# Embedding stage of a language-model block: the second row tile is normalised on ScalarE as scale and shift

## The edit

VectorE normalises only the first row tile, as (h - mean) * rstd. For the second it computes one column, shift = -mean * rstd, and ScalarE computes h * rstd + shift, between its query copies and its chunk copy. The high-part cast and the reuse of h0 and rstd wait for both halves.

```diff
+        shift = m.sb("shift", [P, 2], F32)
+        shift_done, second_done = m.sem("shift_done"), m.sem("second_done")
...
             def quantised_rows(i):
...
                     need(dve, xn_done, i.times(1, -1))
+                    need(dve, second_done, i.times(1, -1))
...
             def inverse_deviations(t):
...
                     dve.wait_ge(std_done, t.times(1, 1))
+                    need(dve, second_done, t.times(1, -1))
...
             def normalised_rows(t):
...
                     need(dve, lo_done, t.times(1, -2))
-                    for s in range(STEPS):
-                        last = nc.vector.tensor_scalar(xn[:, t.slot(3), s, :], h0[:, a, s, :], mv[:, a, s, 0:1], rstd[:, a, s:s + 1],
-                                                       ALU.subtract, ALU.mult)
-                    last.then_inc(xn_done, 1)
+                    need(dve, second_done, t.times(1, -1))
+                    nc.vector.scalar_tensor_tensor(out=shift[:, a:a + 1], in0=mv[:, a, 1, 0:1], scalar=-1.0, in1=rstd[:, a, 1:2],
+                                                   op0=ALU.mult, op1=ALU.mult).then_inc(shift_done, 1)
+                    nc.vector.tensor_scalar(xn[:, t.slot(3), 0, :], h0[:, a, 0, :], mv[:, a, 0, 0:1], rstd[:, a, 0:1],
+                                            ALU.subtract, ALU.mult).then_inc(xn_done, 1)
...
+            def second_half(t):
+                if t.live(NB):
+                    a = t.slot(2)
+                    act.wait_ge(shift_done, t.times(1, 1))
+                    need(act, lo_done, t.times(1, -2))
+                    nc.scalar.activation(xn[:, t.slot(3), 1, :], h0[:, a, 1, :], ACT.Identity, bias=shift[:, a:a + 1],
+                                         scale=rstd[:, a, 1:2]).then_inc(second_done, 1)
+
             def split(t):
...
                     act.wait_ge(xn_done, t.times(1, 1))
+                    act.wait_ge(second_done, t.times(1, 1))
...
                 deviations(i.back(1))
                 split(i.back(2))
                 keep_queries(i.back(5))
+                second_half(i.back(1))
                 keep_chunks(i.back(3))
                 keep_values(i.back(5))
                 keep_squares(i.back(6))
```

## What the kernel has to compute

```python
def _layernorm(x, axis=-1, eps=1e-05):
    m = jnp.mean(x, axis=axis, keepdims=True)
    v = jnp.var(x, axis=axis, keepdims=True)
    return (x - m) / jnp.sqrt(v + eps)

w = jnp.round(jnp.clip(weight / weight_scale, -127, 127))
h = jnp.take(w, x, axis=0) * weight_scale              # x: (64, 256) ids, h: (64, 256, 192)
h = h + attn(_layernorm(h), W_qkv, W_out, b_out)       # 12 heads, -distance of queries as logits
h = h + ffn(_layernorm(h), ...)                        # 16 experts and a shared one
```

## The kernel as it stood

| | before |
|---|---|
| time, median of 3 (lowest to highest) | 2630.08 us (2625.35 to 2630.27) |
| the profiled execution: time, span | 2632.82 us, 2631.1 us |
| TensorE busy, whole span | 2408.3 us (92%) |
| VectorE busy | 1973.4 us (75%) |
| ScalarE busy | 1451.4 us (55%) |
| from 100 to 200 us (embedding): TensorE, VectorE, ScalarE, GpSimd busy | 94.04, 97.14, 78.92, 80.15 us |
| granted TensorE clock there | 0.98 |

### One profiled run, no edit

One profiled execution on the slowest core, in us unless ns is written; L12 is line 12 of the kernel. 1 busy time (PEld: TensorE's weight loads), 2 busy tenths in 40 slices (PEclk: granted clock), 3 DMA queues, 4 the chain that ended last, 5 costly groups with the idle time before them and its releaser, 6 DMA issues. The chain is left out here.

```text
span 2631.1 us, 69253 instructions
## 1 busy us (share of the span) xinstructions
PE 2408.3 (92%) x27356; PEld 1968.6 (75%) x27356; DVE 1973.4 (75%) x4291; ACT 1451.4 (55%) x1844; POOL 1398.7 (53%) x1605
## 2 busy tenths in 40 slices
PE   5999699999999867999966999999999999999997
PEld 4777366666666646888854888888888888888886
DVE  7999799999999844788854666666666666666664
ACT  5777589999999933333332444444444444444442
POOL 7877046767677780111123555555555555555553
PEclk9999699999999988999987999999999999999999
DMA  5776666766776527223333555554455555544542
GB/s 164 212 211 203 136 144 162 166 162 165 162 168 159 134 90 242 72 81 101 84 88 86 105 100 105 100 105 91 82 99 106 99 106 99 104 92 82 99 73 33
DMA packets 358884, 320.77 MB, mean 122 GB/s; under 512 B 159008, under 2 KB 331424, under 8 KB 358560
## 3 DMA queue, kind: packets, MB, share of 16 engines
q1 hardware_dynamic: 303264, 247.09, 36.4%
q0 software_dynamic: 55296, 69.25, 16.2%
HBM read 185.61 MB, written 105.38 MB: 111 GB/s over the span
## 5 line engine op out<-in xcount | busy, mean ns | idle before, releaser
L955 PE MATMUL experts_gu_ps<-experts_chunks,weights_wgu 128*128 128x256 f16 x6144 | 703.7, 273 | 10.3 <-DMA experts_chunks<-experts_rows 8.9
L955 PEld LDWEIGHTS experts_gu_ps<-experts_chunks,weights_wgu 128*128 128x128 f16 x6144 | 598.8, 98 | 76.6 <-DMA experts_chunks<-experts_rows 9.0
L994 ACT ACTIVATE experts_silu<-experts_gu_ps 128x512 f32<-128x512 f32 x384 | 208.4, 595 | 663.7 <-PE experts_gu_ps L960 663.7
L1628 POOL DMA_INDIRECT out<-experts_y,experts_ids x256 | 407.8, 1593 | 261.4 <-DVE experts_y L1729 202.9
L1008 DVE SCALAR_TENSOR_TENSOR experts_h<-experts_gu_ps,experts_silu 128x512 f32<-128x512 f32 x384 | 247.4, 686 | 373.9 <-PE experts_gu_ps L960 294.1
L1616 POOL DMA_INDIRECT experts_rows<-packs,experts_ids x256 | 251.3, 982 | 321.8 <-DVE experts_ids L1711 255.2
L976 PE MATMUL experts_y_ps<-weights_wd,experts_h_hi 128*128 128x192 f16 x3072 | 396.3, 246 | 0.6 <-DVE experts_h_lo L1015 0.6
L797 DVE TENSOR_SCALAR att_dist<-att_d_ps 128x512 f32<-128x512 f32 x576 | 376.6, 679 | 25.2 <-PE att_d_ps L688 12.9
L976 PE MATMUL experts_y_ps<-weights_wd,experts_h_lo 128*128 128x192 f16 x1536 | 377.7, 246 | 0.0
L1015 DVE TENSOR_TENSOR experts_h_lo<-experts_h,experts_h_hi 128x512 f16<-128x512 f32 x384 | 265.8, 692 | 42.6 <-DVE experts_h_lo L1015 0.5
L976 PEld LDWEIGHTS experts_y_ps<-weights_wd,experts_h_hi 128*128 128x128 f16 x3072 | 269.4, 98 | 18.0 <-issue 14.6
(11 more groups left out here) (215 smaller groups left out, 4542.3 us busy)
## 6 DMA issues: line engine op xcount, KB each, us to landing
stacks_moving<-stack SPq DMA_DIRECT2D x128, 192.0 KB
stacks_fixed<-stack SPq DMA_DIRECT2D x256, 96.0 KB
packs<-att_xpack SPq DMA_DIRECT2D x64, 224.0 KB, 3.0
gates_pack<-packs SPq DMA_DIRECT2D x32, 448.0 KB, 4.7
values<-emb_vals SPq DMA_DIRECT2D x64, 204.0 KB, 3.2
att_vals<-values SPq DMA_DIRECT2D x64, 204.0 KB, 3.9
h<-emb_h SPq DMA_DIRECT2D x64, 192.0 KB
stack<-emb_q_parts SPq DMA_DIRECT2D x64, 192.0 KB
```

Source lines behind the costliest of these rows:

```text
L955: pe.matmul(self.gu_ps[v][:, half, j, :], w[v][j][:, s, cols], chunks[v][:, x, tokens], start=j == 0 and c == 0, stop=False, skip_group_ch ...
L994: self.nc.scalar.activation(self.silu[:, u % 2], self.gu_ps[u % 2][:, :, 0, :], ACT.Silu, scale=1.0 / SPLIT).then_inc(self.silu_done, 1)
L1628: nc.gpsimd.indirect_dma_start(out=out_dram, in_=y[:, a, s, :], in_offset=None, compute_op=ALU.add, out_offset=bass.IndirectOffsetOnAxis(a ...
```

## Timing with the edit

The kernel now needs 0.59% more time.

The changed kernel takes 2645.96 us (median of 4 runs, 2643.38 to 2647.45), the kernel before 2630.18 us beside it (2625.35 to 2631.99). The ratio is 1.0059, with a 95% interval of 1.0047 to 1.0071: slower by 12 to 19 us.

A forecast was written before the change was run, and what follows sets the result against it. VectorE paced the embedding stage before; after the change ScalarE's loop would, at 3.90 us a step. 0.30 us of activation less 0.22 us of slack adds 0.08 us, times some 62 steps 5 us: 2635 us, range 2627 to 2643.

The forecast's parts named there:

- Which loop sets the step: Embedding stage: ScalarE's loop through squares copy and VectorE's moments has 0.22 us slack, then sets the step at 3.90 us.
- the slot of the new activation: ScalarE, embedding stage, between query copies and chunk copy: 0.30 us estimated, 0.25 to 0.36 us as range.
- What VectorE saves: Embedding stage: one normalisation less (0.39 us), a one-column product more (some 0.1 us); alone about 0.27 us saved a step.
- The other side: Embedding stage: squares copy not late, TensorE stops the gain near 3.6 us, some 14 us less, 2616 us; faster: chance 0.12.

## Review

### Why the prediction saw the direction and missed the size

The kernel was forecast at 2635 us, 2627 to 2643, and took 2645.96 us. The forecast loss was 5 us, the measured one 15.8 us.

**Main cause of the measured outcome.** In the changed kernel a step of the embedding stage is set by a loop: ScalarE's way from its square root to its squares copy, then VectorE's squares' rest and moments, then ScalarE's next square root. The new activation was put ahead of the squares copy and lengthens the loop by its slot (start to start of the next) of 0.44 us, of which 0.22 us of slack took half. The step went from 3.82 to 4.04 us, 0.22 x 62 = 14 us of the 15.8; the other 2 us are not accounted for. With the activation moved behind the squares copy alone, and all else as changed, the kernel took 2622.57 us, 23 us less than the changed one and 0.26% less than the one before (interval 0.16 to 0.35%).

**Which loop sets the step: right.** The prediction named this loop and its slack: before the change the squares copy ended 0.26 us before VectorE took up the squares' rest, less a handover of 0.04 us. The trace after has the handover at 0.04 us and ends the loop at the same two waits. Two rivals fell. TensorE's wait for the chunk copy had grown from 0.15 to 0.59 us a step, but with the activation behind the chunk copy it was 0.15 us again and the step stayed 4.04 us (that kernel took 2641.13 us). The load on ScalarE as such doesn't cost anything, as the 2622.57 us show.

**The step that failed: the slot of the new activation.** It was taken as 0.30 us, between the 0.20 us of the two-column square root and the 0.40 us of the 384-column cast, with 0.36 us as the upper end. It measured 0.44 us (length 0.54 us). The same sum with it, 3.82 - 0.22 + 0.44, gives 4.04 us, the measured step, and 14 us for the kernel. The interpolation went by the number of columns and took no account of the form of the instruction: the cast has no column operand, the square root one (its bias), the new activation two (shift and reciprocal deviation). With the forms run one after the other on the same 192 columns, ScalarE took 0.353 us with none, 0.445 us with a bias or a scale column and 0.540 us with both; the step was 3.86 us with none and 4.04 us with both. The square root's own row hinted at it: 0.29 us for two columns is a lot.

The page "ScalarE: Activation LUTs" of the Trainium skill, section "What ACT_TABLE_LOAD costs", states 186 ns + 0.833 ns a column for constant scale and bias, about 93 ns more for each pointer operand, and an overlap of about 93 ns between neighbours. By that page the activation is an estimate of 0.53 us and its slot 0.44 us, and the traces agree (0.54 and 0.44 us); the forecast would have come out at 2644 us.

**What VectorE saves: wrong, without effect on the time.** It was put at 0.27 us a step (0.39 us less some 0.1 us would be 0.29). In the one order in which it counts, with the activation as ScalarE's last operation, the step fell by 0.13 us only (3.82 to 3.69). The normalisation that is left takes 0.58 us by itself, where the pair took 0.78 us. From start to start the pair held VectorE for 0.70 us, and the shift and the one normalisation hold it for 0.07 + 0.50 = 0.57 us: the 0.13 us. With the change as it stands the saving is worth nothing: with VectorE normalising both tiles again and ScalarE's activation kept, the kernel took 2645.58 us, the same. The prediction had said so in another form, as it let the loop through ScalarE set the step.

**The other side,** a gain of about 14 us if the squares copy doesn't come late, was in the end seen in part: 7.8 us, once the copy didn't. The forecast let TensorE stop the gain at 3.6 us a step. The trace of that kernel has VectorE busy 96.54 of 100 us, with one marked wait, and TensorE busy 93.28 us with a wait in every step, so it was VectorE's sequence that stopped it, at 3.69 us.

### What to carry to other kernels

An engine that is idle a fifth of the time still has places in its order where nothing fits. Before work is moved there, find the operation of it that another engine waits for soonest, take the slack from the end of that operation to the start of its reader, and put the new work behind it. Price an instruction from a row with the same form, operands included, and not only from rows with more and fewer elements; on a loop that repeats 64 times, 0.14 us too little was 9 us. And before a relief is counted in full, look at what the instruction that stays costs alone: here it was 0.58 us, not half of 0.78.

### What the runs showed of the hardware

**Column operands of ScalarE.** On 128x192 an activation took 0.353 us with constants, 0.445 us with a bias or a scale read from a column, and 0.540 us with both; 0.092 to 0.095 us for a scale column. This was not expected, and as an estimate it is as much as some 125 columns of data: an operation with constants goes from 0.353 to 0.495 us when 192 columns become 384, 0.74 ns a column there (an f32 copy and an f16 cast).

**VectorE stretches beside GpSimd.** The instruction that scales the quantised rows (128x384, written to `emb_h`) takes 0.82 us when GpSimd's subtraction runs over its start. So it is in the trace after, and so it was before (POOL is GpSimd, DVE VectorE):

```profile
203.61 0.68 POOL L261 TENSOR_TENSOR emb_pack<-emb_xn,emb_pack 128x256 f16<-128x256 f32 x1
203.68 0.82 DVE L297 TENSOR_SCALAR emb_h<-emb_q,top_ws 128x384 f32<-128x384 f32 x1
```

With VectorE normalising both tiles beside ScalarE's activation it came late, at 206.06, just after GpSimd's subtraction had ended at 205.34 + 0.68 = 206.02, and took 0.41 us. The first steps of the changed kernel's trace show the same, where the pipeline fills and the two engines meet differently from step to step; the last row is from the last step of the stage:

```profile
20.18 0.60 DVE L330 TENSOR_SCALAR emb_xn<-emb_h,emb_mv,emb_rstd 128x192 f32<-128x192 f32 x1
20.70 0.40 DVE L300 TENSOR_SCALAR emb_h<-emb_q,top_ws 128x384 f32<-128x384 f32 x1
...
25.84 0.58 DVE L330 TENSOR_SCALAR emb_xn<-emb_h,emb_mv,emb_rstd 128x192 f32<-128x192 f32 x1
...
26.34 1.25 DVE L300 TENSOR_SCALAR emb_h<-emb_q,top_ws 128x384 f32<-128x384 f32 x1
26.69 0.67 POOL L263 TENSOR_TENSOR emb_pack<-emb_xn,emb_pack 128x256 f16<-128x256 f32 x1
...
272.67 0.37 DVE L330 TENSOR_SCALAR emb_xn<-emb_h,emb_mv,emb_rstd 128x192 f32<-128x192 f32 x1
```

At 20.70 no subtraction runs and the scaling takes 0.40 us. At 26.34 both subtractions of a step run over it, and it takes 1.25 us, to 27.59, 0.23 us behind the end of the second one (27.36). In the steady step after the change it ends at 204.55 + 0.82 = 205.37, 0.21 us behind GpSimd's end at 205.16. So it seems held up until GpSimd is done for about half its length. The page "SBUF — State Buffer" of the Trainium skill, section "SBUF: two separate sides", describes a port pair that GpSimd shares with VectorE, when VectorE works in a two-port mode or reads two inputs from SBUF, as an exclusive lock, held for the whole instruction. The 0.41 and 0.82 us agree with it in kind, though no run here shows the port itself.

**The half of VectorE's saving that vanished is another matter.** The normalisation that stays takes 0.58 us in nearly every step, against 0.37 and 0.49 us for the two of the pair before the change. GpSimd's subtractions don't explain that: at 20.18 none ran and at 25.84 the first began 0.47 us later, and it took 0.60 and 0.58 us. It took 0.37 us in the last step of the stage (272.67), in which VectorE has no rows left to quantise. In the whole stage the normalisations and shifts take 37.2 + 10.0 us of VectorE where the pairs took 51.6 us, and the first quantising instruction of each step 28.2 us in all in place of 24.2, which together leaves VectorE's total about where it was. With the activation behind the squares copy that instruction was at 24.2 us again, and VectorE's total fell from 1973.4 to 1965.5 us. What lengthens the normalisation stays open: no kernel was run with the shift in another place or left out.
